# Sinkhorn attention on eight cores: a fourth group of places for the column exponents, a fourth image under way, first loads on two queues, and a new order of work

## The diff under test

G gets four groups of nine places instead of three, used in turn by `g_tile`, and a group of column exponents waits only for the reader of the group that held its places before. `KEPT` becomes 4. The first image and the token weights are loaded in two halves with a semaphore each. The front weights are loaded by ScalarE's queue, and the feed-forward weights are loaded after the output weights. On TensorE `spare_product` stands at seven written places of a pass, where `keep_busy` ran at twelve. The order of work is rewritten on all engines: `context` and `out_proj` of an image, its last half-step (h6) and the column scores of the next image now stand at the end of a pass, and `AHEAD` becomes 6. TensorE now waits for the constants of VectorE before its first pass. The descriptor scratch of dynamic DMA is set to 1024.

```diff
-KEPT = 3
+KEPT = 4
+G_SLOTS = 4
-AHEAD, BEHIND = 5, 0
+AHEAD, BEHIND = 6, 0
...
-        G = sb("G", [P, TILES, S])
+        G = sb("G", [P, 9 * G_SLOTS, S])
...
+        def g_tile(image, k):
+            g, i = divmod(k, 9)
+            return G[:, 9 * ((GROUPS * image + g) % G_SLOTS) + i, :]
...
@@ sync: load_x
-                sp.dma_start(x_sb[:], x[n]).then_inc(x_in, 16)
-                if n == 0:
-                    sp.dma_start(tok_w_sb[:], tok_w).then_inc(tok_in, 16)
+                if n > 0:
+                    sp.dma_start(x_sb[:], x[n]).then_inc(x_in, 16)
+                else:
+                    for i, ready in enumerate(first_in):
+                        piece = slice(KC // 2 * i, KC // 2 * (i + 1))
+                        sp.dma_start(x_sb[:, piece, :], x[0, :, piece, :]).then_inc(ready, 16)
+                        sp.dma_start(tok_w_sb[:, piece, :], tok_w[:, piece, :]).then_inc(ready, 16)
@@ sync: one_pass
-                stack_parts(it + 3, 1)
-                store_rows(it + 1)
                 spread_rows(it + 1)
-                load_x(it + 5)
                 store_logs("M", 1, it + 2, k_stack, M_ROW)
-                load_txt(it + 5)
                 stack_parts(it + 4, 0)
+                load_x(it + 6)
+                load_txt(it + 6)
                 store_out(it)
                 store_logs("L", 0, it + 3, q_stack, L_ROW)
+                stack_parts(it + 4, 1)
+                store_rows(it + 2)
@@ gpsimd: one_pass
+                split_left(it + 2, 2)
+                rstd("b", mv_b, rstd_b, it)
                 rstd("c", mv_c, rstd_c, it)
                 split_left(it + 3, 0)
                 split_left(it + 3, 1)
-                split_left(it + 3, 2)
+                add_output_bias(it)
                 rstd("f", mv_f, rstd_f, it + 4)
-                add_output_bias(it)
-                rstd("b", mv_b, rstd_b, it + 1)
                 residuals(it + 4)
                 if it + 4 == 1:
                     mix_factors()
@@ tensor
-            def keep_busy(image, k):
-                if live(image) and k > 1 and k % 2:
+            def spare_product(image):
+                if live(image):
                     nc.tensor.matmul(sums_bank[:, SPARE:SPARE + P], ident[:], ident[:], start=True,
                                      stop=True)
...
+            pe.wait_ge(pool_prep, POOL_FIRST)
+            pe.wait_ge(vector_prep, VECTOR_PREPS)
             for it in schedule.passes:
                 one_pass(it)
@@ scalar: exp_tile, the wait for places in G
-                if phase == COLUMNS and image > 0 and k in (0, 2 * 9):
-                    job = "C_0" if k == 0 else "C_1"
-                    bank, before = schedule.job[job, image - 1]
-                    act.wait_ge(work_full[bank], before + 1)
+                if phase == COLUMNS and k % 9 == 0:
+                    last_in_slot = GROUPS * image + k // 9 - G_SLOTS
+                    if last_in_slot >= 0:
+                        reader, g = divmod(last_in_slot, GROUPS)
+                        bank, before = schedule.job["C_0" if 4 * g < NEAR else "C_1", reader]
+                        act.wait_ge(work_full[bank], before + 1)
@@ scalar, before its first pass
+                for dst, src in ((wqk_raw, wqk), (wv_sb[:], wv), (bqk_sb[:], bqk)):
+                    act.dma_start(dst, src).then_inc(front_in, 16)
+                act.dma_start(bv_sb[:], bv.partition_broadcast(P)).then_inc(front_in, 16)
...
@@ the host
-    nc = bacc.Bacc("TRN2", target_bir_lowering=False, num_devices=CORES)
+    nc = bacc.Bacc("TRN2", target_bir_lowering=False, num_devices=CORES,
+                   dynamic_dma_scratch_size=1024)
```

More of the change, by code:

```diff
@@ L55 @@
 NBANK = 3
+SPARE = 512 - P
 RING = 4
@@ L880, in embed @@
                     return
[L881 to L884, removed]
+                if t == 0 and n > 0:
+                    pe.wait_ge(x_in, 16 * n)
                 job = f"E_{t}"
@@ L975, in one_pass @@
[L975 to L998, removed]
+                embed(it + 5, 0)
@@ L999, in one_pass @@
+                for k in range(6, 8):
+                    score_tile(it + 3, FIRST, k)
+                turn_logs("M", it + 2, 1)
+                score_tile(it + 3, FIRST, 8)
+                project(it + 4, 0)
+                ffn_down(it, 1)
+                embed(it + 5, 1)
+                for k in range(4):
                     score_tile(it + 2, PLAN, k)
                 project(it + 4, 1)
-                for k in range(5, 15):
+                score_tile(it + 2, PLAN, 4)
+                ffn_down(it, 2)
@@ L1011, in one_pass @@
                 turn_h2(it + 1, 1)
-                for k in range(23, 25):
+                score_tile(it + 2, PLAN, 16)
+                spare_product(it + 1)
+                for k in range(17, 20):
                     score_tile(it + 2, PLAN, k)
[L1014 to L1017, removed]
+                spare_product(it + 1)
+                values(it + 4, 0)
@@ L1018, in one_pass @@
+                for k in range(20, 24):
+                    score_tile(it + 2, PLAN, k)
                 h4(it + 2, 0)
-                score_tile(it + 2, PLAN, 26)
+                for k in range(24, TILES):
+                    score_tile(it + 2, PLAN, k)
+                for k in range(9, 11):
+                    score_tile(it + 3, FIRST, k)
                 h4(it + 2, 1)
-                for k in range(13, 17):
+                for k in range(11, 13):
+                    score_tile(it + 3, FIRST, k)
@@ L1022, in one_pass @@
+                ffn_up(it + 1, 0)
+                for k in range(13, 16):
                     score_tile(it + 3, FIRST, k)
                 h4(it + 2, 2)
-                ffn_down(it, 2)
-                score_tile(it + 3, FIRST, 17)
+                for k in range(16, 20):
+                    score_tile(it + 3, FIRST, k)
                 t4(it + 2)
-                for k in range(18, 21):
+                for k in range(20, 22):
                     score_tile(it + 3, FIRST, k)
-                ffn_up(it + 1, 0)
@@ L1037, in one_pass @@
                 ffn_up(it + 1, 1)
-                t5(it + 2)
                 score_tile(it + 4, FIRST, 0)
                 ffn_up(it + 1, 2)
+                score_tile(it + 4, FIRST, 1)
+                t5(it + 2)
+                for k in range(2, 4):
+                    score_tile(it + 4, FIRST, k)
                 ffn_up(it + 1, 3)
+                turn_logs("L", it + 3, 0)
                 ffn_up(it + 1, 4)
-                turn_logs("L", it + 3, 0)
-                score_tile(it + 4, FIRST, 1)
+                ffn_up(it + 1, 5)
@@ new lines, in one_pass @@
+                h6(it + 2, 0)
+                h6(it + 2, 1)
+                values(it + 4, 1)
+                score_tile(it + 4, FIRST, 4)
+                h6(it + 2, 2)
+                for k in range(4):
+                    score_tile(it + 3, COLUMNS, k)
+                values(it + 4, 2)
+                t6(it + 2)
+                score_tile(it + 3, COLUMNS, 4)
+                ffn_down(it + 1, 0)
+                for k in range(5, 9):
+                    score_tile(it + 3, COLUMNS, k)
@@ new lines, in one_pass @@
+                context(it + 2, 0)
+                score_tile(it + 3, COLUMNS, 9)
+                score_tile(it + 4, FIRST, 5)
+                for k in range(10, 12):
+                    score_tile(it + 3, COLUMNS, k)
+                context(it + 2, 1)
+                turn_hn(it + 5, 0)
+                for k in range(12, 15):
+                    score_tile(it + 3, COLUMNS, k)
+                out_proj(it + 2, 0)
+                for k in range(15, 17):
+                    score_tile(it + 3, COLUMNS, k)
@@ new lines, in one_pass @@
+                out_proj(it + 2, 1)
+                for k in range(17, 20):
+                    score_tile(it + 3, COLUMNS, k)
+                out_proj(it + 2, 2)
+                for k in range(20, 22):
+                    score_tile(it + 3, COLUMNS, k)
+                spare_product(it + 3)
+                score_tile(it + 3, COLUMNS, 22)
+                turn_hn(it + 5, 1)
+                score_tile(it + 3, COLUMNS, 23)
+                spare_product(it + 2)
+                spare_product(it + 2)
@@ L1046, in _ @@
+                for k in range(24, 26):
+                    score_tile(it + 3, COLUMNS, k)
+                spare_product(it + 2)
+                score_tile(it + 3, COLUMNS, 26)
+                spare_product(it + 2)
+            pe.wait_ge(pool_prep, POOL_FIRST)
+            pe.wait_ge(vector_prep, VECTOR_PREPS)
             for it in schedule.passes:
@@ L1162, in one_pass @@
                     gelu(it, k)
-                exp_tile(it + 3, FIRST, 0)
+                for k in range(5):
+                    exp_tile(it + 3, FIRST, k)
                 copy_sums(it + 1, 2)
-                for k in range(1, 4):
-                    exp_tile(it + 3, FIRST, k)
+                for k in range(10):
```

(76 more changed lines are left out.)

162 lines of the change are left out of this document (37 added, 125 removed).

## What the kernel has to compute

```python
h = concat([cls, patches @ W + b, txt])                  # 274 x 192
x = layernorm(h)
q, k, v = heads(x @ Wq + bq), heads(x @ Wk + bk), heads(x @ Wv + bv)   # 12 heads of 16
M = q @ k.T / 4                                           # 12 x 274 x 274
u = v_ = 0
for _ in range(3):                                        # log-domain Sinkhorn
    u  = -log(S) - logsumexp(M + v_, axis=-1)
    v_ = -log(S) - logsumexp(M + u,  axis=-2)
attn = exp(M + u + v_) * S
y = concat_heads(attn @ v) @ Wo + bo + x
h = h + ln_g * (y - mean(y)) / sqrt(var(y)) + ln_b
h = h + gelu(layernorm(h) @ W0 + b0) @ W1 + b1
```

## Baseline

| | before |
|---|---|
| median of 3 runs | 617.17 us (614.13 to 617.48) |
| profiled execution, own time | 617.98 us |
| its span, slowest core | 616.3 us |
| spans of the eight cores | 603.9 to 616.3 us |
| granted TensorE clock of the cores | 0.880 to 0.896 |
| TensorE matmul busy | 517.6 us (84%) |
| VectorE busy | 367.6 us (60%) |
| ScalarE busy | 374.3 us (61%) |
| GpSimd busy | 129.5 us (21%) |

### One profiled run, no edit

How to read it: one execution, slowest core, us unless ns; L and a number is a source line. 1 busy time by engine, 2 the same in 40 slices (tenths; PEclk the granted TensorE clock), 3 DMA queues, 4 the chain that set the end, 5 groups by cost and what they waited for, 6 DMA issues and landing times.

```text
span 616.3 us, 13822 instructions; the slowest of 8 cores (603.9 to 616.3 us)
## 1 busy us (share of the span) xinstructions
PE 517.6 (84%) x4992; PEld 334.7 (54%) x4992; DVE 367.6 (60%) x1263; ACT 374.3 (61%) x1460; POOL 129.5 (21%) x208
## 2 busy tenths in 40 slices
PE   3546448987999999999899989998999799969957
PEld 2435116643665566566656655665566256625636
DVE  5344647366785696658855797579547843661150
ACT  1012538664788677758667777777776776763312
POOL 3228729700050105010501031103110101011010
PEclk9776658799799997999889999997799679968978
DMA  6422021023002300121012201200121001000000
GB/s 154 128 65 67 24 69 38 5 60 98 2 5 60 97 4 5 54 65 53 7 40 73 59 4 44 73 19 3 39 62 34 3 2 36 9 2 16 28 10 20
DMA packets 33854, 25.22 MB, mean 41 GB/s; under 512 B 6449, under 2 KB 32314, under 8 KB 33786
## 3 DMA queue, kind: packets, MB, share of 16 engines
q1 hardware_dynamic: 33786, 24.34, 14.3%
HBM read 10.57 MB, written 2.81 MB: 22 GB/s over the span
## 4 chain that ended last, share of the span: by engine, by line
PE 51%; ACT 16%; DVE 9%; SPq 8%; POOL 5%; DMA 4%; issue 4%; ACTq 0%; DVEq 0%; POOLq 0%
PE score L686 10%; ACT G L1070 9%; PE sums_bank L701 8%; PE work L850 6%; PE work L874 5%; PE work L889 4%; SPq L451 4%; PE work L798 4%; ACT score L1070 3%; PE sums_bank L711 2%; ACT PL L1070 2%; POOL out_sb L561 2%; PE sums_bank L720 2%; DMA a_spread<-a_rows_dram 2%; PE work L832 2%
## 5 line engine op out<-in xcount | busy, mean ns | idle before, releaser
L1070 ACT ACTIVATE score<-score,neg_r 128x274 f32<-128x274 f32 x216 | 99.5, 463 | 106.3 <-DVE neg_r L1215 105.0
L686 PE MATMUL score<-k_stack,q_stack 96*128 96x274 bf16 (+1 forms) x384 | 97.7, 328 | 34.5 <-DMA k_stack<-qk_parts 20.1
L1215 DVE TENSOR_REDUCE neg_r<-score 128x1 f32<-128x274 f32 x216 | 85.5, 433 | 57.8 <-PE score L686 48.3
L1070 ACT ACTIVATE G<-score,neg_c 128x274 f32<-128x274 f32 x216 | 102.5, 497 | 26.2 <-DVE neg_c L1215 13.7
L1215 DVE TENSOR_REDUCE neg_c<-score 128x1 f32<-128x274 f32 x216 | 87.2, 437 | 23.4 <-PE score L686 16.6
L1070 ACT ACTIVATE PL<-score 128x274 f32<-128x274 f32 x216 | 83.0, 432 | 22.4 <-PE score L686 19.5
L686 PEld LDWEIGHTS score<-k_stack,q_stack 96*128 96x128 bf16 (+1 forms) x384 | 33.0, 103 | 84.9 <-ACT PL L1070 22.6
L889 PE MATMUL work<-tok_w_sb,x_sb 128*128 128x192 f32 (+1 forms) x192 | 47.4, 415 | 17.7 <-DMA h_sb<-in_cls 10.7
L686 PE MATMUL score<-q_stack,k_stack 99*128 99x274 bf16 x192 | 51.5, 301 | 12.3 <-ACT G L1070 7.3
L586 POOL TENSOR_TENSOR rstd_b<-mv_b,minus_half 128x3 f32<-128x3 f32 x8 | 7.1, 885 | 226.4 <-DVE mv_b L1370 226.4
L889 PEld LDWEIGHTS work<-tok_w_sb,x_sb 128*128 128x128 f32 (+1 forms) x192 | 40.0, 222 | 22.9 <-issue 13.9
(11 more groups left out here) (187 smaller groups left out, 967.8 us busy)
## 6 DMA issues: line engine op xcount, KB each, us to landing
x_sb<-in_x SPq DMA_DIRECT2D x8, 588.0 KB, 5.6
q_stack<-qk_parts SPq DMA_DIRECT2D x48, 72.0 KB, 2.7
k_stack<-qk_parts SPq DMA_DIRECT2D x48, 72.0 KB, 2.7
a_spread<-a_rows_dram SPq DMA_DIRECT2D x32, 68.5 KB
k_stack<-qk_parts SPq DMA_DIRECT2D x48, 36.0 KB, 2.1
q_stack<-qk_parts SPq DMA_DIRECT2D x48, 36.0 KB, 2.1
out_tokens<-out_sb SPq DMA_DIRECT2D x8, 192.0 KB
a_rows_dram<-a_row SPq DMA_DIRECT2D x8, 137.0 KB, 2.3
```

The source lines that it names most:

```text
L686: last = nc.tensor.matmul(score[ring][:, 0:S], still[:, h, P * c:P * c + P], move[:, h, 0:S], start=True, stop=True)
L1070: nc.scalar.activation(dst, score[ring][:, 0:S], ACT.Exp, accum_out=total[:, col:col + 1], **bias).then_inc(score_free[ring], 1)
L1215: nc.vector.tensor_reduce((neg_r, neg_c)[phase][:, col:col + 1], tile[:, 0:S], op=ALU.max, axis=AX_X, negate=True).then_inc(max_ready[phas ...
```

## Measured

Change in run time: -4.7%.

| | before | after |
|---|---|---|
| median | 617.33 us (4 runs, 614.13 to 619.42) | 588.44 us (4 runs, 586.58 to 589.29) |
| ratio to before, 95% interval | | 0.9532 (0.9484 to 0.9580) |
| profiled execution, own time | 617.98 us | 587.98 us |
| its span, slowest core | 616.3 us | 586.2 us |
| spans of the eight cores | 603.9 to 616.3 us | 578.8 to 586.2 us |

The account below looks back on a forecast made before the run. TensorE's in-order stream was taken as the bound. From 617 us, 10 (idle products), 5 (fourth group) and 2 (fill) came off, giving 600, taken as 602 us for new waits; range 584 to 617 us.

Parts of the forecast that it names:

- The bound: Where the change acts, TensorE's in-order stream, busy 56 to 57 of every 60 us, was taken to bind the kernel.
- The idle products: On TensorE, twelve per image become seven; forty fewer are 17 us, counted at 60%: 10 us gained.
- The fourth group: With four places only the second group of column exponents waits for the previous image's context product: 5 us gained.
- The fill and the drain: Start and end of the kernel: 2 us gained in the fill, a wait behind GpSimd's mixing stays; drain unchanged.
- The strongest other side: Fewer idle products lower the steady passes' clock by 0.04, adding 19 us; with longer fill 623 us; chance of slower 0.11.

## Review

### Why the prediction held, and which of its steps did not

The forecast was 602 us with a range of 584 to 617; 588.44 us lies in it, near its lower end. The direction was right, but the forecast gain of 15 us was about half of the measured 28.9 us, and the sum behind it was not right. Its largest term was too large and the term that carries the gain too small, so that the total landed in the range is in part luck.

**The main cause, measured.** ScalarE's logarithms of the row sums and of the column sums, one of each per image, cut a pass into a half with the column scores and a half with PLAN and FIRST. ScalarE stands idle less in the half of a pass with the column scores: 4.7 us instead of 8.2 us (medians over the third to fifth image of all eight cores, at full clock), and with that the pass fell from 61.46 to 57.73 us. In the new order TensorE's first feed-forward product and first context product stand between column score tiles, so ScalarE takes exponents while TensorE works on them. That needs the fourth group of places, because column exponents of an image are then written before the context product of the image before has read its own. With those two blocks put back ahead of column tile 4, the new order with four groups measured 0.9846 of the time before (0.9777 to 0.9915); with three groups as well it measured 1.0049 (1.002 to 1.0077). The full change measured 0.9532. So the places are worth 2.0% and the position of the blocks 3.1%, what the clock lost in starved stretches included. At full clock a pass took 61.41 us without both, 60.22 us with the places and 57.73 us with both. Seven times that difference is 26 us, an estimate, of the 32.5 us between the whole kernels without both and with both (620.97 and 588.44 us). Part of the remainder is clock: it fell in 15 of the 24 column halves without both, in 18 with the places alone, and in none with both. The rest of the new order therefore gives nothing by itself: without both it is as slow as the kernel before. Neither piece works in the old order: the four groups alone gave 0.9972 (0.9924 to 1.0021), and four groups with the first column tiles spread among the blocks gave 1.017.

**The bound: read wrongly.** The prediction took TensorE's in-order stream for the bound because it was busy 56 to 57 of 60 us, and concluded that only work taken from TensorE, or its last idle time, could shorten a pass. In a pass at full clock the half with the column scores was first at TensorE's pace (16.0 us until the first column exponent), then mostly at ScalarE's pace, with tiles 0.47 us apart while each score product shows 0.29 us. The Trainium skill, "Perfetto Trace Analysis", section "Identifying the Most-Contended Engine", calls the share of matmul busy time a poor measure of how close TensorE is to its roofline, because the instructions are pipelined, and names its share of peak arithmetic and the busy share of the weight loads instead. The trace shows how far the readings lie apart: in that half the loads were busy 20.79 of 30.65 us while the products read as 29.37 us.

**The idle products: the largest term, far too large.** The prediction took 40 fewer idle products for 17 us of busy time and counted 10 us. Taking five per image out of the old order shortened the half with the column scores by 0.2 us at full clock (30.44 against 30.65 us), and the kernel became 0.8% slower, ratio 1.008 (1.0027 to 1.0132). Putting five back into the new order lengthened the same half by 0.5 us per pass (28.61 against 28.11 us), which over seven passes makes an estimate of 3.5 us; the kernel's ratio to before was then 0.9547 (0.944 to 0.9653), against 0.9532 without the five. Two things make them cheap. One takes only 0.22 us of TensorE's stream where it reads as 0.4 us busy, so even 40 of them fill only 9 us. And in the old order the five stood where TensorE waited for ScalarE anyway.

**The fourth group: right as a wait, far too small in size.** The prediction counted 5 us for it, from 8.6 us of TensorE's waits and 26.2 us in which ScalarE was idle ahead of the column exponents. Of these 26.2 us only 12.3 us were a wait for the context product; 13.7 us were a wait for VectorE's maxima. Taking the wait away in the old order changed the time by nothing that can be measured (0.9972). What the places open is the reordering: in one and the same new order they were worth 2.0%, 12.5 us of 617.

**The fill and the drain.** The prediction gave 2 us of gain in the fill and none in the drain. On core 0 the first half-step's logarithm came 1.9 us later, and the drain was 1.4 us shorter. The first product still waited 10.7 us, as foreseen, so loading the first image in two halves brought its start no gain. TensorE's waits for the key stack fell from 20.1 to 7.4 us, but a wait behind GpSimd's mixing of the feed-forward weights stayed, also as foreseen. GpSimd mixes until 63.6 us and only then splits the third block of image 0. VectorE waits 14.1 us for that block's transfer before it takes the next image's first block, and TensorE waits 12.3 us for VectorE at its query and key products.

**The strongest other side.** The prediction named a clock that falls for want of idle products as the way to a slower kernel. In the old order that is what happened when they were taken out: mean clocks of 0.868 to 0.879 instead of 0.880 to 0.896, and twelve instead of six of the 24 halves with PLAN and FIRST (three images, eight cores) at a fallen clock. In the new order none of these 24 halves had a fallen clock, with seven idle products or with twelve, and the cores' mean clock rose to 0.897 to 0.908.

**What stays open.** With the two blocks a small step of VectorE (the weights of the last half-step) was moved, and no run took the two blocks and that step apart. The half with PLAN and FIRST fell from 30.8 to 29.6 us in every kernel with the new order, but that is not a gain of its own: ScalarE's idle time in it stayed at 7.0 us (before, after and without both pieces), its busy time fell because work had moved to the other half, and the order without places and spread blocks had the pass of the kernel before. Why four groups with the first column tiles spread made the old order slower is seen only as more waits of ScalarE and a clock that fell more often; its idle products had moved too. Nor was it tried whether the new order still needs its seven idle products.

### What to carry to other kernels

Find out in which pace each half of a pass runs before pricing a product: where score tiles start as far apart as ScalarE's exponents, a short extra product of TensorE costs little (0.2 us per pass for five here), and taking it out brings little. Here the gain lay in moving long blocks from ahead of ScalarE's work to between its tiles. The tiles in flight bound what that can cover: four banks of 0.47 us are 1.9 us, and behind blocks of 2.0 and 2.4 us ScalarE still waited 1.2 and 1.1 us. A buffer that lets this happen can be worth far more than the wait that it removes in the old order; judge it together with the order that it permits.

### What the runs showed of the hardware

In the places shown here, the granted clock fell right behind stretches in which TensorE was idle for part of the time. In the new order with the blocks ahead of tile 4, TensorE was busy 1.68 of 3 us and the next 3 us had a mean clock of 0.54, so nearly all of them were spent at the lower of its two levels, 1.2 instead of 2.4 GHz. The kernel before shows the same on its slowest core, twice in 20 us, in stretches of 5 us:

```profile
290.00:295.00 5.00, 3.90 (x26) 2.22 (x25) 4.80 (x22) 4.16 (x19) 0.00 (x0) 1.00 0.00 2
295.00:300.00 5.00, 4.77 (x21) 4.70 (x22) 4.16 (x18) 1.05 (x4) 1.54 (x2) 0.66 0.04 9
300.00:305.00 5.00, 4.14 (x27) 2.29 (x25) 4.85 (x16) 4.90 (x27) 4.78 (x8) 1.00 0.03 8
305.00:310.00 5.00, 5.00 (x29) 3.43 (x28) 2.01 (x8) 3.96 (x22) 1.79 (x3) 0.57 0.01 4
```

The pass with these four stretches took 65.6 us, against 61.46 us on a core that kept its clock. Not every such stretch is followed by a fall. On core 3 of the new order with the blocks ahead of tile 4, TensorE was also busy 2.28 of 3 us (286 to 289 us), and the next 3 us stayed at 1.00.

The section "What's actually happening" of "TensorE: Matmul & The Clock Gate" in the Trainium skill says that activity releases the throttle. The run that only left out five idle products per image fits that: with the order as it was, the mean clocks of the cores were 0.868 to 0.879, against 0.880 to 0.896, and twelve of 24 halves with PLAN and FIRST had a fallen clock, against six. The kernel was 0.8% slower, although its half with the column scores at full clock was 0.2 us shorter.
